# Column sums of five adjacency units taken on TensorE instead of VectorE, in a two-layer graph kernel

## The chip, the cores and the metric

One NeuronCore of a Trainium2 chip runs the whole program. The metric is the time of one execution on the device in microseconds (us), as a median over several runs. Engine names are those of the profile: PE is TensorE's matmul, PEld its weight load, DVE is VectorE, ACT is ScalarE, POOL is GpSimd, SP is SyncE, which issues most of the DMAs; SPq, DVEq are the queues of instructions ahead of an engine.

## The reference

The input is a feature matrix x (4096 x 128) and a dense stored adjacency matrix adj (4096 x 4096), both fp32. Two graph layers are added onto x, each behind a layer norm and a ReLU:

```python
def _L0_gnn_ref(input, adjacencyMatrix, W):
    d_inv_sqrt = jnp.sum(adjacencyMatrix, axis=1) ** (-0.5)
    A_norm = adjacencyMatrix * d_inv_sqrt[:, None] * d_inv_sqrt[None, :]
    h = A_norm @ input
    return h @ W.T

h = jnp.maximum(_layernorm(x, axis=-1), 0.0)
x = x + _L0_gnn_ref(h, adj, L0_gnn_W)
h = jnp.maximum(_layernorm(x, axis=-1), 0.0)
x = x + _L1_gnn_ref(h, adj, L1_gnn_W1, L1_gnn_W2, L1_gnn_b)
```

The second layer mixes 16 kernels of W2 with node weights, multiplies by adj once more, adds a bias and takes a ReLU. What matters for this change is the first layer: the degree of a row, which is the sum of a row of adj, has to be known before that row's features can enter a product.

## The kernel before, in words

The host hands in adj and its transpose adj_t. Nodes are taken in eight groups of 512 (`CH`), a group in four tiles of 128 (`G`). The program has three stages. The first (0 to 268 us in the profile) computes all degrees and multiplies the scaled features by adj_t, in 28 steps k of one tile (`feat[:, k, :]` against up to seven chunks of 512 columns, L945 to L955) and a closing part for the last group. The second mixes the 16 kernels. The third streams adj_t once more.

The first stage runs over panels q = 0 to 7, four steps each. Panel q's four feature tiles need the degrees of group q. The row sums of adj are column sums of adj_t, and they are gathered from pieces that come in at different times:

- `part` (DVE, `add_strip`, L711): a running sum over the strips of adj_t that earlier steps have loaded.
- `near` (DVE, `column_sum`, L722): the sum over the panel's units. A unit is a 512 x 512 block of adj_t, held in one of 13 buffers `slots` as 128 partitions x 4 pieces (`UJ`) of 512. `panel_places(q)` (L247) lists the units of a panel: q to q + 3, at most four (`E` = 3). DVE adds each unit in two halves of 1024 columns, `low` and `high` (L730 for the first unit, L732 and L733 for each later one), then folds 1024 to 512 (L735) and adds `part` (L737), which gives `col_sum`, 128 x 512.
- For panels 1 to 3, the far rest, from adj itself, summed by ACT with an accumulator (`natsum`, L500).

PE then turns `col_sum` into row sums: four products of a 128 x 128 tile of it (stationary) with a column of ones (moving, one column) into four columns of PSUM, `psrow` (`row_sums`, L921 to L925). An fp32 product is issued as two instructions on PE, each with a weight load of its own. DVE adds `natsum` (L745), ACT takes the root (L503), DVE makes the coefficients (L678 to L754), ACT makes the panel's feature tiles (L478), and PE goes on with the panel's four steps (L949).

The order of the work is written out by hand. On PE, `row_sums(q)` stands behind the last step of panel q - 1 for q up to 3 (L954), and inside that step, behind its second chunk, for later panels (L950). On DVE each panel is `column_sum`, `degrees`, then four `add_strip` (L776 to L781). SP's queue is in program order as well (L368 to L403): panel 1's four units are asked for early (L377), then strips 4 to 6, the far part of panel 2, strip 7 and panel 2's four units (L378 to L382). `load_strip` (L320) waits until the ring of strips has room, which is until an earlier step has been multiplied on PE and added on DVE. Units are signalled one by one by `s_panel[q % 2][i]`.

Of the kernel before, what the change touches and what calls it, by code (L numbers as in the profile page):

```python
# [5 lines left out]
P = 128  # L6
# [23 lines left out]
def group_at(p):  # L30
# [4 lines left out]
UNIT_SLOT = {(1, 1): 8, (2, 1): 9, (3, 1): 10, (4, 1): 11,  # L35
# [6 lines left out]

# [5 lines left out]

LAST_UNITS = [(1, 5), (5, 5), (3, 7), (4, 7), (7, 7), (0, 8), (2, 8), (6, 8)]
E = 3  # L50


FIRST = 4
# [7 lines left out]
def two_graph_layers(nc, x_in, adj, adj_t, w_t, w1, w2, b, out):  # L61
# [3 lines left out]
    CH = 512  # L65
    NC = N // CH
    G = CH // P
# [4 lines left out]
    UJ = 4  # L72
    NU = T // UJ
    EPS = 1e-5
    NM = NC - 1
    LATE = (E + 2) * G
    assert F == P and NC == 8 and NU == 8 and G == UJ

    with ExitStack() as ctx:
        def sb(name, shape, dtype=F32):  # L80
            return ctx.enter_context(nc.sbuf_tensor(name, shape, dtype))

        def sem(name):
            return ctx.enter_context(nc.semaphore(name))

        def alloc(stack, name, shape, dtype=F32):
            return stack.enter_context(nc.sbuf_tensor(name, shape, dtype))
# [6 lines left out]
        ones = sb("ones", [P, 2])  # L94
# [23 lines left out]
        with ExitStack() as early:  # L118
            slots = alloc(early, "slots", [P, 13, UJ * CH])
# [33 lines left out]
        with ExitStack() as early:  # L153
            part = alloc(early, "part", [P, NM * CH])
            near = alloc(early, "near", [P, 2 * CH])
            col_sum = alloc(early, "col_sum", [P, CH])
# [8 lines left out]
        psrow = ps[5][:, 0:G]  # L165
# [16 lines left out]
        s_far = [sem(f"far_landed{i}") for i in range(3)]  # L182
        s_panel = [[sem(f"panel_landed{h}{i}") for i in range(E + 1)] for h in range(2)]
        s_ring = [sem(f"strip_landed{i}") for i in range(RS)]
# [6 lines left out]
        s_rows = sem("rowsum_ready")  # L191
# [43 lines left out]
        block = ctx.enter_context(nc.Block())  # L235
        adj_u = adj_t.rearrange("(u j p) i -> u p j i", j=UJ, p=P)

        def tile(buf, t):
            return buf[:, t * P:(t + 1) * P]
# [7 lines left out]
        def panel_places(q):  # L247
            return range(q, min(q + E, NC - 1) + 1)

        def strip_runs(k):  # L250

            p = k // G
            if p == NM:
                return []
            runs = [(0, p - E - 1)] if p > E + 1 else []
            return runs + ([(p, NM)] if p < NM else [])
# [18 lines left out]
        def chunk_of(k, c):  # L275

            p, q = k // G, c + 1
            if (p, q) in UNIT_SLOT:
                return slots[:, UNIT_SLOT[p, q], (k % G) * CH:(k % G + 1) * CH]
            slot = strip_base(k)  # L280
            for a, b_ in strip_runs(k):
                if a <= c < b_:
                    return strips[:, slot + c - a, :]
                slot += b_ - a
            raise KeyError((k, c))
# [10 lines left out]
        def panel_landed(q, i):  # L296
            return 16 * sum(i < len(panel_places(r)) for r in range(2 - q % 2, q + 1, 2))

        def slot_run(first, n):
            return slots[:, first:first + n, :].rearrange("p s i -> p (s i)")  # L300
# [4 lines left out]
        def far_width(q):  # L305
            return (NC - 1 - (q + E)) * CH

        def far_of(q, t):
            n = far_width(q)
            return slot_run(FAR_SLOT[q], NC - 1 - (q + E))[:, t * n:(t + 1) * n]  # L310

# [349 lines left out]
        def _(dve):  # L661
            v = Steps(s_v)

            def then(instruction, step):
                step.inc(instruction)
                step.wait(dve)
# [55 lines left out]
            def column_sum(q):  # L722

                first = True
                for i, p in enumerate(panel_places(q)):
                    held = slots[:, UNIT_SLOT[p, q], :]
                    dve.wait_ge(s_panel[q % 2][i], panel_landed(q, i))
                    low, high = held[:, 0:2 * CH], held[:, 2 * CH:4 * CH]
                    if first:
                        then(nc.vector.tensor_tensor(near[:, :], low, high, ALU.add), v)  # L730
                    else:
                        then(nc.vector.tensor_tensor(near[:, :], near[:, :], low, ALU.add), v)  # L732
                        then(nc.vector.tensor_tensor(near[:, :], near[:, :], high, ALU.add), v)  # L733
                    first = False
                then(nc.vector.tensor_tensor(near[:, 0:CH], near[:, 0:CH], near[:, CH:2 * CH], ALU.add), v)  # L735
                dve.wait_ge(s_strip_added, q * G)
                nc.vector.tensor_tensor(col_sum[:, :], near[:, 0:CH], part[:, (q - 1) * CH:q * CH],  # L737
                                        ALU.add).then_inc(s_colsum, 1)
# [37 lines left out]
            for q in range(1, NC):  # L776
                column_sum(q)
                degrees(q)
                if q < NM:
                    for k in range(q * G, (q + 1) * G):  # L780
                        add_strip(k)  # L781
                if q == 4:
                    stats_x(2)
                    scales_x(2)
# [133 lines left out]
        def _(pe):  # L918
            pe.wait_ge(s_const, 7)

            def row_sums(q):  # L921
                pe.wait_ge(s_colsum, q)
                for t in range(G):
                    ins = nc.tensor.matmul(psrow[:, t:t + 1], tile(col_sum, t), ones[:, 0:1], start=True, stop=True)
                ins.then_inc(s_rowps, 1)  # L925

            def y_product(g, first=False, node_used=True):
# [17 lines left out]
            for k in range(NM * G):  # L945
                pe.wait_ge(s_feat, k + 1)
                pe.wait_ge(s_ring[k % RS], ring_landed(k))
                for c in range(NM):
                    ins = nc.tensor.matmul(total[c][:, :], feat[:, k, :], chunk_of(k, c), start=k == 0, stop=False)  # L949
                    if k % G == G - 1 and k // G + 1 > E and c == 1:  # L950
                        row_sums(k // G + 1)
                ins.then_inc(s_step, 1)

                if k % G == G - 1 and k // G + 1 <= E:  # L954
                    row_sums(k // G + 1)  # L955
# [91 lines left out]
            for c in range(NM):  # L1047
                for k in range(NM * G, T):
                    ins = nc.tensor.matmul(total[c][:, :], feat[:, k, :], chunk_of(k, c), start=False, stop=k == T - 1)  # L1049
# [74 lines left out]
```

## Time and profile before

| what | us |
|---|---|
| median of 3 runs | 603.22 |
| lowest, highest of them | 603.02, 608.57 |
| the profiled execution, its own time | 606.84 |
| span of the profiled execution, first to last instruction | 605.1 |
| PE busy in it | 544.7 (90%) |
| DVE busy in it | 414.0 (68%) |

The profile shows one execution. Its start times are counted from the first instruction. Within its rows, PEclk is the clock that was granted to TensorE, as a share of the full 2.4 GHz (0.50 is 1.2 GHz). The profiled execution took 3.62 us longer than the median of the runs, so a difference found in it is carried over to the median.

### The profile page before, as it was taken

The page shows a single profiled execution, that of the slowest core. Times are in us where ns is not written, and L with a number is a line of the kernel's source. Part 1 is how long each engine was busy: PE and PEld are TensorE (multiplying, and loading weights), DVE is VectorE, ACT ScalarE, POOL GpSimd, SP SyncE. Part 2 cuts the span into 40 slices and gives each one's busy share as a digit, 9 for nine tenths or more (in the row PEclk, how much of TensorE's full clock was granted, in tenths as well). Part 3 has the DMA queues.
Part 4 walks back from the last instruction along what each step waited for, and adds up shares of the span by engine and source line. Part 5 has one row for each costly group of instructions (what it writes and reads, how often), then busy time and mean ns, then how long its engine had stood idle before and what let it go on. Part 6 is the DMA issues. An engine that isn't in the chain of part 4 may idle for free.

```text
span 605.1 us, 6464 instructions
## 1 busy us (share of the span) xinstructions
PE 544.7 (90%) x1952; PEld 348.4 (58%) x1952; DVE 414.0 (68%) x750; ACT 277.4 (46%) x489; POOL 100.0 (17%) x115
## 2 busy tenths in 40 slices
PE   0954396989999999999999999898999999999997
PEld 0321242444444444557777777676787787777875
DVE  2545767959694314237678888869777877877875
ACT  4254120200101011225667668777666666666663
POOL 0000000000000000004455656789000000000000
PEclk9978599898999999999999999999999999999999
DMA  8999989999396686810000000007999999999931
GB/s 352 399 425 398 420 299 413 391 371 381 132 345 201 216 292 219 312 62 1 1 2 1 1 1 1 2 1 227 357 356 358 385 345 376 359 356 381 359 134 35
DMA packets 62044, 146.19 MB, mean 242 GB/s; under 512 B 2480, under 2 KB 8768, under 8 KB 59456
## 3 DMA queue, kind: packets, MB, share of 16 engines
q1 hardware_dynamic: 56944, 142.61, 63.8%
q10 hardware_dynamic: 5072, 3.23, 1.8%
q8 instruction: 14, 0.23, 0.1%
q14 instruction: 14, 0.11, 0.1%
HBM read 143.74 MB, written 2.10 MB: 241 GB/s over the span
## 4 chain that ended last, share of the span: by engine, by line
PE 75%; DVE 8%; DMA 8%; SPq 5%; ACT 2%; issue 2%; DVEq 0%; ACTq 0%
PE ps L949 22%; PE ps L1013 18%; PE ps L1019 10%; DMA slots<-adj_t 5%; SPq L341 4%; PE ps L1049 4%; PE ps L998 4%; PE ps L941 4%; PE ps L943 4%; PE ps L942 4%; DMA slots<-adj 3%; DVE accs L842 2%; DVE adj_lo L852 1%; PE ps L1005 1%; PE ps L936 1%
## 5 line engine op out<-in xcount | busy, mean ns | idle before, releaser
L852 DVE TENSOR_TENSOR adj_lo<-units,adj_hi 128x2048 fp32r<-128x2048 f32 x64 | 149.1, 2333 | 37.0 <-ACT adj_hi L576 37.0
L576 ACT ACTIVATE adj_hi<-units 128x2048 fp32r<-128x2048 f32 x64 | 122.8, 1922 | 61.8 <-PE ps L1019 61.8
L949 PE MATMUL ps<-strips,feat 128*128 128x512 f32 x248 | 117.5, 620 | 24.1 <-ACT feat L478 24.1
L1013 PE MATMUL ps<-adj_hi,mixed_hi 128*128 128x512 f32 x256 | 101.4, 396 | 1.2 <-ACT adj_hi L576 1.2
L949 PEld LDWEIGHTS ps<-strips,feat 128*128 128x128 f32 x248 | 49.7, 202 | 89.3 <-issue 77.3
L1013 PE MATMUL ps<-adj_hi,mixed_lo 128*128 128x512 f32 x256 | 99.9, 390 | 0.0
L430 POOL TENSOR_TENSOR accs<-accs,prods 128x512 f32<-128x512 f32 x32 | 45.4, 1418 | 318.0 <-DVE accs L842 317.7
L565 ACT ACTIVATE prods<-ps,node 128x128 f32<-128x128 f32 x256 | 69.7, 385 | 33.1 <-PE ps L943 25.6
L949 PE MATMUL ps<-slots,feat 128*128 128x512 f32 x144 | 72.2, 637 | 7.5 <-ACT feat L478 7.5
L1019 PE MATMUL ps<-adj_lo,mixed_hi 128*128 128x512 f32 x256 | 70.8, 398 | 1.3 <-DVE adj_lo L852 1.3
L720 DVE TENSOR_TENSOR part<-part,strips 128x3072 f32<-128x3072 f32 (+6 forms) x27 | 60.3, 2232 | 12.6 <-DMA strips<-adj_t 11.0
L503 ACT ACTIVATE root<-rows,zero 128x4 f32<-128x4 f32 x7 | 2.1, 297 | 123.2 <-DVE rows L747 75.2
L1013 PEld LDWEIGHTS ps<-adj_hi,mixed_hi 128*128 128x128 f32 x256 | 48.1, 188 | 17.4 <-issue 6.1
L941 PE MATMUL ps<-w_hi,h_hi 128*128 128x512 f32 x128 | 53.9, 421 | 3.9 <-DVE accs L842 3.9
L1019 PEld LDWEIGHTS ps<-adj_lo,mixed_hi 128*128 128x128 f32 x256 | 45.6, 188 | 16.4 <-DVE adj_lo L852 7.5
L1013 PEld LDWEIGHTS ps<-adj_hi,mixed_lo 128*128 128x128 f32 x256 | 48.1, 188 | 9.7
L949 PEld LDWEIGHTS ps<-slots,feat 128*128 128x128 f32 x144 | 28.3, 201 | 40.5 <-issue 32.5
L842 DVE SCALAR_TENSOR_TENSOR accs<-ps,node,prods 128x128 f32<-128x128 f32 x128 | 36.0, 344 | 22.0 <-PE ps L943 12.5
L943 PE MATMUL ps<-w_hi,h_lo 128*128 128x512 f32 x128 | 50.2, 392 | 0.0
L942 PE MATMUL ps<-w_lo,h_hi 128*128 128x512 f32 x128 | 50.0, 391 | 0.0
L842 DVE SCALAR_TENSOR_TENSOR accs<-ps,node,accs 128x128 f32<-128x128 f32 x128 | 35.8, 343 | 0.4
L941 PEld LDWEIGHTS ps<-w_hi,h_hi 128*128 128x128 f32 x128 | 24.1, 188 | 11.9 <-DVE accs L842 6.0
(103 smaller groups left out, 520.9 us busy)
## 6 DMA issues: line engine op xcount, KB each, us to landing
units<-adj_t SPq DMA_DIRECT2D x64, 1024.0 KB, 7.0
slots<-adj_t SPq DMA_DIRECT2D x25, 1024.0 KB, 13.1
slots<-adj SPq DMA_DIRECT2D x5, 2048.0 KB, 18.0
strips<-adj_t SPq DMA_DIRECT2D x4, 1792.0 KB, 16.8
strips<-adj_t SPq DMA_DIRECT2D x4, 1536.0 KB, 16.0
strips<-adj_t SPq DMA_DIRECT2D x4, 1280.0 KB, 14.5
strips<-adj_t SPq DMA_DIRECT2D x4, 1024.0 KB, 9.5
strips<-adj_t SPq DMA_DIRECT2D x8, 512.0 KB, 4.3
```

Of the source, the lines that this page charges most:

```text
L430: step.inc(nc.gpsimd.tensor_tensor(a, a, p[:, CH:2 * CH], ALU.add))
L565: ins = nc.scalar.activation(prods[:, t, k * F:(k + 1) * F], mix_bank(q, t)[:, kk * F:(kk + 1) * F], ACT.Copy, scale=node[:, par, t * K + ...
L576: nc.scalar.activation(adj_hi[u % 2][:, :], unit[u], ACT.Copy).then_inc(s_hi, 1)
L720: nc.vector.tensor_tensor(dst, dst, strip_ahead(k), ALU.add).then_inc(s_strip_added, 1)
L842: ins = nc.vector.scalar_tensor_tensor(out=acc, in0=mix_bank(q, t)[:, kk * F:(kk + 1) * F], scalar=node[:, par, t * K + k:t * K + k + 1], ...
L852: nc.vector.tensor_tensor(adj_lo[u % 2][:, :], unit[u], adj_hi[u % 2][:, :].bitcast(F32), ALU.subtract).then_inc(s_lo, 1)
L941: nc.tensor.matmul(dst, lh, rh, start=first, stop=False)
L942: nc.tensor.matmul(dst, lh, rl, start=False, stop=False)
L943: return nc.tensor.matmul(dst, ll, rh, start=False, stop=last)
L949: ins = nc.tensor.matmul(total[c][:, :], feat[:, k, :], chunk_of(k, c), start=k == 0, stop=False)
L1013: nc.tensor.matmul(out_bank[h][:, :], m, adj_hi[u % 2][:, j * CH:(j + 1) * CH], start=False, stop=False)
L1019: ins = nc.tensor.matmul(out_bank[h][:, :], tile(mixed_hi, u * UJ + j), adj_lo[u % 2][:, j * CH:(j + 1) * CH], start=False, stop=(u == NU ...
```

## The change

DVE leaves out the last units of three panels: three of four in panel 1, and one of four in panels 2 and 3 (`BY_PE`). PE sums these units itself. For each of them it takes the unit's 16 blocks of 128 x 128 as stationary operand against the column of ones and adds them up in the four columns of `psrow`, ahead of the four products with `col_sum`, which now add onto the same columns. The units' landing and, for panels 2 and 3, the reading of the row sums before are waited for by PE.

```diff
+BY_PE = {1: 3, 2: 1, 3: 1}
...
                 for i, p in enumerate(panel_places(q)):
+                    if i >= len(panel_places(q)) - BY_PE.get(q, 0):
+                        break
                     held = slots[:, UNIT_SLOT[p, q], :]
...
             def row_sums(q):
+                places = list(enumerate(panel_places(q)))
+                mine = places[len(places) - BY_PE.get(q, 0):]
+                for i, p in mine:
+                    pe.wait_ge(s_panel[q % 2][i], panel_landed(q, i))
+                    if q > 1 and i == mine[0][0]:
+                        pe.wait_ge(s_rows, q - 1)
+                    for t in range(G):
+                        for j in range(UJ):
+                            block = slots[:, UNIT_SLOT[p, q], j * CH + t * P:j * CH + (t + 1) * P]
+                            nc.tensor.matmul(psrow[:, t:t + 1], block, ones[:, 0:1],
+                                             start=i == mine[0][0] and t == 0 and j == 0, stop=False)
                 pe.wait_ge(s_colsum, q)
                 for t in range(G):
-                    ins = nc.tensor.matmul(psrow[:, t:t + 1], tile(col_sum, t), ones[:, 0:1], start=True, stop=True)
+                    ins = nc.tensor.matmul(psrow[:, t:t + 1], tile(col_sum, t), ones[:, 0:1],
+                                           start=not mine, stop=not mine or t == G - 1)
                 ins.then_inc(s_rowps, 1)
```

On PE, around the row sums of panel 1, the order before is (a product with `col_sum` is L924, a step's product L949; what an instruction waits for stands in brackets):

```order
L949 MATMUL ps<-strips,feat 128x512 [waits strip_landed3,features_ready]
L949 MATMUL ps<-strips,feat 128x512 x6
L924 MATMUL ps<-ones,col_sum 128x1 [waits column_sum_ready]
L924 MATMUL ps<-ones,col_sum 128x1 x3
L949 MATMUL ps<-slots,feat 128x512 [waits strip_landed4,features_ready]
```

and with the change (L935 is a product with a block of a unit, L939 one with `col_sum`, L965 a step's):

```order
L965 MATMUL ps<-strips,feat 128x512 [waits strip_landed3,features_ready]
L965 MATMUL ps<-strips,feat 128x512 x6
L935 MATMUL ps<-ones,slots 128x1 [waits panel_landed11]
L935 MATMUL ps<-ones,slots 128x1 x15
L935 MATMUL ps<-ones,slots 128x1 [waits panel_landed12]
L935 MATMUL ps<-ones,slots 128x1 x15
L935 MATMUL ps<-ones,slots 128x1 [waits panel_landed13]
L935 MATMUL ps<-ones,slots 128x1 x15
L939 MATMUL ps<-ones,col_sum 128x1 [waits column_sum_ready]
L939 MATMUL ps<-ones,col_sum 128x1 x3
L965 MATMUL ps<-slots,feat 128x512 [waits strip_landed4,features_ready]
```

Ahead of the four products of panel 1 there now stand 48 more, in three lots that each wait for one unit. Around panel 3, PE has with the change:

```order
L965 MATMUL ps<-strips,feat 128x512 x5
L935 MATMUL ps<-ones,slots 128x1 [waits rowsum_ready,panel_landed13]
L935 MATMUL ps<-ones,slots 128x1 x15
L939 MATMUL ps<-ones,col_sum 128x1 [waits column_sum_ready]
L939 MATMUL ps<-ones,col_sum 128x1 x3
L965 MATMUL ps<-slots,feat 128x512 [waits strip_landed4,features_ready]
```

where before the four L924 stood directly behind the step. Panel 2 has the same form. On DVE, the column sum of panel 1 before is

```order
L730 TENSOR_TENSOR near<-slots 128x1024
L732 TENSOR_TENSOR near<-near,slots 128x1024
L733 TENSOR_TENSOR near<-near,slots 128x1024
L732 TENSOR_TENSOR near<-near,slots 128x1024
L733 TENSOR_TENSOR near<-near,slots 128x1024
L732 TENSOR_TENSOR near<-near,slots 128x1024
L733 TENSOR_TENSOR near<-near,slots 128x1024
L735 TENSOR_TENSOR near<-near 128x512
L737 TENSOR_TENSOR col_sum<-near,part 128x512
```

and with the change

```order
L734 TENSOR_TENSOR near<-slots 128x1024
L739 TENSOR_TENSOR near<-near 128x512
L741 TENSOR_TENSOR col_sum<-near,part 128x512
```

so six additions of 128 x 1024 are gone from it; in panels 2 and 3 two each.

## Rows read from the trace of the kernel before

**Rows 1.** The page's head and two lines in 40 slices of 15.1 us.

```profile
span 605.1 us, 6464 instructions
...
PE   0954396989999999999999999898999999999997
...
DMA  8999989999396686810000000007999999999931
```

**Rows 2.** Chain that ended last, 48 to 134 us: start, us, what.

```profile
48.96 14.67 DMA slots<-adj_t
...
67.72 1.88 PE ps L924 x8
...
72.09 8.44 PE ps L949 x14
...
80.55 0.33 SPq L327
...
82.78 15.13 DMA slots<-adj_t
...
102.00 1.07 PE ps L924 x8
...
105.57 26.77 PE ps L949 x56
132.34 0.80 PE ps L924 x8
```

**Rows 3.** Busy time by stage: stretch, us, busy of each engine, PEclk, DMA share, GB/s.

```profile
135.60:268.10 132.50, 132.46 (x343) 61.83 (x343) 69.68 (x146) 16.45 (x40) 0.00 (x0) 0.98 0.70 248
268.10:400.00 131.90, 128.05 (x576) 96.40 (x576) 100.06 (x373) 90.14 (x297) 77.06 (x90) 1.00 0.00 1
```

**Rows 4.** Busy time and granted clock in short stretches, columns as in group 3.

```profile
53.00:54.00 1.00, 0.12 (x1) 0.00 (x0) 0.00 (x0) 1.00 (x1) 0.00 (x0) 1.00 1.04 385
...
56.00:57.00 1.00, 0.00 (x0) 0.00 (x0) 0.77 (x1) 1.00 (x1) 0.00 (x0) 0.50 1.05 387
...
69.60:72.00 2.40, 0.00 (x0) 0.00 (x0) 1.81 (x9) 0.75 (x3) 0.00 (x0) 0.50 1.08 456
...
76.00:77.00 1.00, 1.00 (x3) 0.28 (x3) 1.00 (x1) 0.00 (x0) 0.00 (x0) 0.78 1.01 401
77.00:80.00 3.00, 3.00 (x9) 1.33 (x8) 2.90 (x2) 0.20 (x1) 0.00 (x0) 1.00 0.50 198
98.00:99.00 1.00, 0.54 (x2) 0.00 (x0) 0.99 (x1) 0.00 (x0) 0.00 (x0) 1.00 1.02 430
...
103.00:104.00 1.00, 0.06 (x1) 0.00 (x0) 0.50 (x3) 0.30 (x1) 0.00 (x0) 0.88 1.03 430
...
134.00:135.00 1.00, 0.00 (x0) 0.00 (x0) 0.83 (x7) 0.00 (x0) 0.00 (x0) 0.73 0.73 150
```

**Rows 5.** Timeline of DVE in the column sums: start, us, line [idle before <-releaser].

```profile
55.54 1.23 DVE L730 TENSOR_TENSOR near<-slots 128x1024 f32<-128x1024 f32 x1 [5.31 <-DMA slots<-adj_t]
58.32 1.23 DVE L732 TENSOR_TENSOR near<-near,slots 128x1024 f32<-128x1024 f32 x1 [1.55 <-DMA slots<-adj_t]
...
63.73 1.22 DVE L732 TENSOR_TENSOR near<-near,slots 128x1024 f32<-128x1024 f32 x1 [0.21 <-DMA slots<-adj_t]
...
66.97 0.69 DVE L737 TENSOR_TENSOR col_sum<-near,part 128x512 f32<-128x512 f32 x1
...
95.31 1.23 DVE L732 TENSOR_TENSOR near<-near,slots 128x1024 f32<-128x1024 f32 x1 [0.23 <-DMA slots<-adj_t]
...
127.16 0.69 DVE L737 TENSOR_TENSOR col_sum<-near,part 128x512 f32<-128x512 f32 x1
```

**Rows 6.** L924 alone: duration ns min/median/max; then stretches: PE, PEld, PEclk.

```profile
L924 PE MATMUL ps<-ones,col_sum x56: 167/250/371, 67.7 to 233.8; 128*128 128x1 f32 x56
...
67.70:69.60 1.90, 1.86 (x8) 1.78 (x8) 0.50 1.03 433
102.00:103.10 1.10, 1.05 (x8) 0.97 (x8) 1.00 0.93 391
```

## The prediction

> **What bounds the kernel now.** I read the 40 slices first. The digits of PE are low only in the first 120 us and 9 almost all the way from there; DMA is near 9 in that first part [rows 1]. So time can be won or lost in two ways: early, where PE waits for data and for degrees, and later by anything that is put into PE's stream. The chain of waits says which event is late at each panel [rows 2]. Panel 1 waits for its last unit to land, then for DVE's tail, then for the eight L924; step 4 (72.09 to 80.53) then releases SP at 80.55, which only now asks for strip 7 and panel 2, and these land at 97.9. Panel 2 again ends with a landing, DVE's tail, L924 at 102.00. From 105.57 on the chain is PE alone: the 56 instructions of panel 2's steps, then panel 3's L924 at 132.34 with nothing between. In the rest of the first stage PE is busy 132.46 of 132.50 us, and the second stage hangs on PE too [rows 3]. I conclude that a delay of panel 1 is handed on whole: the units of panel 2 are asked for later by as much, and behind 105.57 there is no gap that could take it up. SP has not asked for anything while it waits for step 4, as DMA at half use between 77 and 80 us shows [rows 4].
>
> **What goes.** Ten additions of 1.23 us leave DVE, six, two and two [rows 5]. Their worth is not 12.3 us, only what stands behind the last landing. In panel 1 the last unit is there at 63.73 and `col_sum` is done at 67.66 (66.97 + 0.69): at most 3.9 us. In panel 2 the same tail ends at 102.00, but PE itself is busy with step 7 until 98.54 (0.54 of the slice from 98 [rows 4]): at most 3.5 us. In panel 3 `col_sum` is ready at 127.85 [rows 5] and PE comes only at 132.34: nothing. DVE's shorter sums are in time everywhere: panel 1's `col_sum` at about 58.3 (55.54 + 1.23 + two of 0.69 with gaps), panel 2's at about 99.3 (95.31, two additions, the same two folds).
>
> **What a product costs.** One product on PE is two instructions, each with a load of 128 x 128 weights, and only one column to multiply, so there is nothing under which the next load could hide. L924 is the same form, and the trace has it at both clocks [rows 6]. At 0.50 eight took 1.86 us with the longest one 0.37: (1.86 - 0.37) / 7 = 0.213 us each. At 1.00 eight took 1.05, with the median one 0.25: 0.114 us each. A unit is 16 products, 32 instructions: 6.82 us at the low clock, 3.65 at the high one. DVE took about 2.5 us for a unit.
>
> The Trainium skill (TensorE: Matmul & The Clock Gate, LDWEIGHTS) has a load take its 128 columns over 1.2 GHz, 107 ns, with no dependence on the clock granted. Our row at 1.00 agrees within 7%, our row at 0.50 has twice that; by the rule the total below would be +3.3 us, by the rows it is several times as much, and the rows decide.
>
> **Panel 1.** PE ends step 3 at 53.12 and then idles; the granted clock is 0.50 from 56 us on [rows 4]. The first unit that PE takes has landed when DVE starts on it, at 58.32 [rows 5], so PE starts there, at the low clock. It has 96 new instructions and then the eight. The later two units land 2.7 us apart, faster than PE's 6.82, so PE never waits for them. If the clock stays: 58.32 + 96 x 0.213 + 1.86 = 80.63, where before the eight ended at 69.58. That is 20.45 of new work, of which 9.40 lie in the time in which PE idled: **+11.05 us**. Queued behind it on PE are steps 4 to 7; behind step 4 SP's queue with strip 7, panel 2 and what follows; behind the row sums DVE's `degrees` and its four additions of strips.
>
> Does the clock stay? In every restart of this trace it rose within dense L949: at 72.09 PE starts at the low clock and it is up within the slice from 76, mean 0.78 [rows 4]. L924 shows no rise: it ran at 0.50 in panel 1 and the 2.4 us behind it are at 0.50. It doesn't seem to hold the clock either: in panel 3 eight stood directly behind L949 and the clock fell within 134 to 135 us, about 2 us after the last L949 ended, while in panel 2 PE idled 3.5 us and it fell only within 103 to 104 [rows 4], 5 us after. I take the low clock for all of panel 1. The restart in step 4 begins cold before and after, and I set no difference.
>
> The Trainium skill (TensorE: Matmul & The Clock Gate, What's actually happening) says that activity releases the throttle and idling brings it back. If a stream of loads with one-column products counts as activity, panel 1 would cost +2.7 us instead of +11.05. No row here has such a stream longer than eight; this is rival one.
>
> **Panel 2.** Step 7 and the landing of the last unit move together with SP's request, both by 11.05. Relative to that PE ends step 7 at 98.54, does 32 x 0.114 = 3.65 and the eight in 1.05: 103.24 against 103.05 before. DVE's tail is replaced by PE's own work of the same length: **+0.2 us**. With the low clock for all of it: 32 x 0.213 + 1.86 - 4.51 = +4.2 us, the upper bound.
>
> **Panel 3.** Here PE is the chain and 32 instructions are put into it: +3.65 at the high clock. If it falls about 2 us after the last L949, as it did there, some 2.4 of the 4.6 us run at half speed, 2.4 us more; in panel 2 it held to the end. I take half, **+4.85 us**. All at the low clock: 32 x 0.213 + 1.86 - 0.80 = +7.9, the upper bound; 3.65 the lower.
>
> **Sum.** 11.05 + 0.2 + 4.85 = 16.1 us. The profiled execution, 606.84, would become 622.9; its median counterpart, 603.22, becomes **619.3 us**. The bounds with the low clock in all of panel 1 are 11.05 + 0.2 + 3.65 = +14.9 and 11.05 + 4.2 + 7.9 = +23.1. The cold restarts may each shift by about 1 us with where the clock rises, so the own range is 614 to 626.4.
>
> **Rivals.**
> 1. The products raise the clock in panel 1, as L949 did in step 4, whose stretch at the low clock was 4.35 us (72.09 to about 76.4 [rows 4]). The same stretch holds 20 instructions and the other 84 go at 0.114: 58.32 + 4.35 + 9.6 = 72.3, +2.7. With +0.2 and +3.65 the sum is +6.6: 609.8 us. For it: PE is in fact never idle there. Against it: the rows above.
> 2. The loads have one price at either clock, near the 0.107 us of the skill. Then panel 1 ends at 58.32 + 104 x 0.107 + 0.15 = 69.6, level; panel 2 -0.1, panel 3 +3.4: 606.5 us, which is no change. Against it is the 0.50 row of L924.
> 3. Not slower but faster: in a long row the loads overlap one another, which eight in a row with a fresh semaphore wait could hide from us. With p us for an instruction, panel 1 changes by 104 p - 11.1 (but no less than 40 p - 5.7, since the last unit lands at 63.73), panel 2 by 40 p - 4.4, panel 3 by 32 p. All three together cross zero at p = 0.088. At p = 0.05 DVE's tail is really gone: -3.7, -2.4, +1.6, so 598.7 us. Against it: L924's 0.114 is already a pipelined figure of seven intervals.
> 4. The delay is made, but taken up later. That needs a wait behind 105.57 that is not PE's own, and the 132.46 of 132.50 us leave none: 603 to 608 us.
>
> **How the numbers follow.** The forecast has 0.80, rival 1 0.10, rival 2 0.05, rival 3 0.03, rival 4 0.02. The range must reach rival 1 below, and the low clock in every panel above: 609 to 626.4 us. One per cent is 6.0 us, about what a measurement of this kernel can tell from no change. Faster by over 1%: rival 3, 0.03. Within 1%: rivals 2 and 4 and a little of the first, 0.08. Slower: 0.89.
>
> **What would show it.** Right: panel 1's one-column products run from about 58.3 to 80.6 with the clock at 0.50 throughout, 0.213 us each; step 4 starts near 83, panel 2's units are asked for near 92, the low use of DMA from 77 us lasts some 11 us longer; panel 2's row sums end 4.7 us after step 7; panel 3's products add at least 3.65 us between step 11 and the wait for features; PE is dense from there and the first stage ends some 16 us later, the later stages being as long as before. Wrong: the clock at 1.00 before panel 1's products end, spacings under 0.1 us, a panel 2 whose units land at the old time, or a later stage that is shorter.

## The result, and the profile after

The change makes the kernel slower: 624.93 us as a median of 4 runs (620.90 to 626.75), a ratio of 1.0327 to the kernel before (95% interval 1.0249 to 1.0406). The forecast was 619.3 us, slower. Profiled execution against profiled execution, on which its sum was made, the difference is 623.54 - 606.84 = 16.7 us where 16.1 were worked out. The parts that make up this difference are not all those of the forecast, as the rows show.

The chain of waits of the changed kernel, from panel 1 to panel 4 (start us, us, what). L935 is a product with a block of a unit, L939 one with `col_sum`, L965 a step's product, L343 SP's request of a panel's units:

```profile
58.55 20.64 PE ps L935 x96
79.20 1.72 PE ps L939 x8
...
83.41 9.34 PE ps L965 x14
92.77 0.33 SPq L329
...
95.07 16.33 DMA slots<-adj_t
111.45 5.16 PE ps L935 x32
116.61 1.72 PE ps L939 x8
...
120.83 25.72 PE ps L965 x56
146.54 3.47 PE ps L935 x32
150.01 0.91 PE ps L939 x8
...
153.41 22.20 PE ps L965 x46
```

In panels 1 and 2, where before DVE's tail stood in the chain [rows 2, 5], PE's own products now stand in it, 96 and 32 of them; in panel 3, where nothing stood between the steps and the row sums, there are now 32. DVE's sum of panel 1 is long ready (start us, us, line):

```profile
57.80 0.69 DVE L741 TENSOR_TENSOR col_sum<-near,part 128x512 f32<-128x512 f32 x1
```

It is done at 58.49 and used at 79.1. The granted clock in these stretches (us, busy PE, PEld, DVE, ACT, POOL, then PEclk, DMA share, GB/s):

```profile
58.00:60.00 2.00, 1.45 (x7) 1.45 (x7) 0.49 (x1) 1.07 (x2) 0.00 (x0) 0.50 1.04 383
...
75.00:80.00 5.00, 5.00 (x25) 5.00 (x25) 0.00 (x0) 0.00 (x0) 0.00 (x0) 0.50 0.74 296
...
84.00:86.00 2.00, 2.00 (x3) 0.66 (x2) 2.00 (x1) 2.00 (x5) 0.00 (x0) 0.50 0.01 4
...
110.00:113.00 3.00, 2.32 (x16) 1.55 (x14) 1.28 (x2) 0.00 (x0) 0.00 (x0) 1.00 0.99 413
113.00:116.00 3.00, 3.00 (x18) 3.00 (x18) 0.00 (x0) 0.00 (x0) 0.00 (x0) 0.58 1.03 434
...
148.00:150.00 2.00, 2.00 (x21) 2.00 (x20) 0.00 (x0) 0.00 (x0) 0.00 (x0) 1.00 0.85 263
```

PE and PEld are busy all the time from 58.55 and yet the clock stays at 0.50 for the whole of panel 1. An instruction takes 20.64 / 96 = 0.215 us there and 3.47 / 32 = 0.108 us in panel 3, at 1.00. DMA stands still at 84 us, since SP waits for step 4. Set beside the chain of before [rows 2], the delay builds up so:

| event | before | after | delay |
|---|---|---|---|
| panel 1's row sums end | 69.60 | 80.92 | 11.3 |
| SP asks for strip 7, behind step 4 | 80.55 | 92.77 | 12.2 |
| panel 2's last unit has landed | 97.91 | 111.40 | 13.5 |
| panel 2's row sums end | 103.07 | 118.33 | 15.3 |
| step 11 ends | 132.34 | 146.55 | 14.2 |
| panel 3's row sums end | 133.14 | 150.92 | 17.8 |
| the span's end | 605.1 | 621.7 | 16.6 |

Of the 17.8 us, 1.2 come back behind panel 3's row sums: 0.6 in the steps that follow at once (22.20 us for 46 instructions, 22.80 before) and 0.6 in the second stage. But for that, the delay up to there is the delay of the kernel.

### The profile page after: what moved, and what is told of

Read it like the earlier page. It is cut to its first block, busy times and chain, and to the rows that moved or that the text cites. A ratio compares the mean times of both kernels' runs of the same rounds, so it can differ in the third digit from the quotient of the medians.

```text
span 621.7 us, 6771 instructions
## 1 busy us (share of the span) xinstructions
PE 574.5 (92%) x2112; PEld 378.2 (61%) x2112; DVE 401.6 (65%) x740; ACT 277.3 (45%) x489; POOL 99.9 (16%) x115
## 4 chain that ended last, share of the span: by engine, by line
PE 77%; DMA 9%; DVE 8%; ACT 2%; issue 2%; SPq 1%; DVEq 0%; ACTq 0%
PE ps L965 23%; PE ps L1029 18%; PE ps L1035 9%; DMA slots<-adj_t 8%; PE ps L935 5%; PE ps L1065 4%; PE ps L1014 4%; PE ps L957 3%; PE ps L959 3%; PE ps L958 3%; DVE accs L846 2%; DVE adj_lo L856 1%; PE ps L1021 1%; DMA slots<-adj 1%; PE ps L939 1%
## 5 line engine op out<-in xcount | busy, mean ns | idle before, releaser
L965 PE MATMUL ps<-strips,feat 128*128 128x512 f32 x248 | 118.1, 623 | 23.7 <-ACT feat L480 23.7
L965 PEld LDWEIGHTS ps<-strips,feat 128*128 128x128 f32 x248 | 49.5, 201 | 89.0 <-issue 77.8
L965 PE MATMUL ps<-slots,feat 128*128 128x512 f32 x144 | 71.4, 631 | 7.5 <-ACT feat L480 7.5
L965 PEld LDWEIGHTS ps<-slots,feat 128*128 128x128 f32 x144 | 28.3, 201 | 40.5 <-issue 32.5
L935 PE MATMUL ps<-ones,slots 128*128 128x1 f32 x160 | 29.4, 320 | 5.9 <-DMA slots<-adj_t 5.9
```

The source lines that it names most:

```text
L935: nc.tensor.matmul(psrow[:, t:t + 1], block, ones[:, 0:1], start=i == mine[0][0] and t == 0 and j == 0, stop=False)
```

## The experiments

All were built from these two kernels. A ratio is against the kernel before, run beside it on the same chip.

**The change once more.**

> The change itself once more, for its spread and its granted clock: 620 to 627 us, longer where the mean granted clock is lower. The first time it was 21.5 us above before by medians but 16.7 us by the two profiled executions; if that gap is only where the clock happens to rise and fall, it shrinks or grows here.

Measured: 623.24 us (620.42 to 627.09), ratio 1.030 (1.0253 to 1.0347). The kernel before, run 11 times beside it, has 605.97, which is 17.3 us less; the first comparison had set the change against a low 603.38. Within these runs the longest, 627.09, has a mean granted clock of 0.951 and the shortest, 620.42, one of 0.961, as expected. In its profiled execution, the shortest, the clock held through panel 2's products, in which it fell the first time:

```profile
109.87 3.73 PE ps L935 x32
113.60 1.54 PE ps L939 x8
```

**One panel at a time.** `BY_PE` was cut to one panel in each of three kernels:

```diff
-BY_PE = {1: 3, 2: 1, 3: 1}
+BY_PE = {1: 3}
```

and likewise `{2: 1}` and `{3: 1}`.

> Only panel 1's three units on PE. My theory (the products cost a weight load each at the clock granted, 0.213 us at 0.50, and stand on the path): the 96 instructions run from about 58.5 to 79 us at 0.50, panel 1's row sums end some 11.3 us later than before, and that is handed on: 11 to 13 us in the whole time, about three quarters of the change's. The rival (the delay is one of transfers, because panel 2 and its strips are asked for later and collide) expects that panel 1 alone gives the full 16 to 21 us. Products that cost nothing expect 0 or a gain of up to 3.9 us.

> Only panel 2's last unit on PE. My theory: 32 instructions behind step 7, at 1.00 as long as the clock holds, in place of DVE's tail: +0.2 us if it holds, up to +4.2 us if it falls within them; in the whole change this panel lost 3.0 us (0.7 of them a landing that PE waited for). So 0 to +4 us. The rival by which only late transfers count expects no change at all, since panel 1 is as before and nothing is asked for later until step 8.

> Only panel 3's last unit on PE. My theory: the column sum has long been ready and PE has no gap, so the 32 instructions are added whole: +3.5 us if the clock holds, up to +6 us if it falls within them. A theory by which TensorE's products replace DVE's work one for one expects no change.

Measured: panel 1 alone 616.47 us, ratio 1.0165 (1.0121 to 1.0209); panel 2 alone 606.59, 1.0011 (0.9982 to 1.004); panel 3 alone 610.77, 1.0089 (1.0056 to 1.0123); before beside them 606.18. In us these are 10.0 (7.3 to 12.7), 0.7 (-1.1 to 2.4) and 5.4 (3.4 to 7.5). That they add up to the 16.1 of the forecast means no more than these intervals allow. The rival by which late transfers make the whole delay falls, because panel 3, which asks for nothing late, is slower by itself (its row sums add 3.58 us in the chain), and panel 1 alone gives 10 and not 16 to 21 us. In the chain of the kernel with panel 1 alone the row sums of panel 3 follow at once on the steps again:

```profile
58.68 20.64 PE ps L935 x96
...
95.00 16.28 DMA slots<-adj_t
111.38 1.24 DVE near L736
...
119.75 26.13 PE ps L965 x56
145.87 0.80 PE ps L939 x8
149.17 20.01 PE ps L965 x46
```

The 10.0 us lie below the 11 to 13 that were expected, and the chain shows why for its execution. Panel 1's row sums end 11.4 us later than before and panel 3's 13.5, but the span ends only 10.1 later. Of what comes back, 2.8 us lie in the 46 instructions behind panel 3's row sums, which took 22.80 before. PE waits there 2.5 us for features in both kernels. Before, the clock had fallen when the steps began (first two lines); with panel 1 alone it held (last two):

```profile
135.64 22.80 PE ps L949 x46
135.50:137.00 1.50, 1.36 (x2) 0.84 (x3) 1.50 (x1) 1.25 (x4) 0.00 (x0) 0.50 1.05 407
...
145.00:150.00 5.00, 2.49 (x13) 1.58 (x12) 2.73 (x9) 1.67 (x5) 0.00 (x0) 1.00 0.58 180
150.00:154.00 4.00, 4.00 (x11) 1.72 (x10) 3.79 (x3) 0.27 (x1) 0.00 (x0) 1.00 1.05 396
```

The profiled executions with panel 2 alone and with panel 1's last unit alone have the same 20.01 us. So the time of one panel holds, beside the price of its products, what the clock does at that place, 2.8 us in these executions. Why it held there no run shows. In the chain with panel 2 alone the row sums of panel 2 take 6.32 us from the end of step 7, 1.8 more than before, though the time shows only 0.7.

**The last unit of panel 1 alone**, `BY_PE = {1: 1}`.

> Panel 1's last unit alone on PE. My theory: PE can start only at the landing, 63.7 us, and takes 32 x 0.213 + 1.86 = 8.7 us at the low clock, where DVE's tail and the eight took 5.9: +2.8 us, all of it handed on, so +2 to +5 us with the restarts. A price of 0.114 (clock risen) would give a gain of 0.4 us; a price per unit that is a third of panel 1's 11.3 us would give +3.8 us.

Measured: 610.39 us, ratio 1.0046 (1.0014 to 1.0078), which is 2.8 us (0.8 to 4.7). The ten runs spread from 605.7 to 612.65; the profiled one, 605.95, is among the short ones, with the 2.8 us given back behind panel 3. Its chain starts at the landing and takes 8.71 us, as priced:

```profile
49.17 14.68 DMA slots<-adj_t
63.89 6.99 PE ps L935 x32
70.88 1.72 PE ps L939 x8
```

The row sums end at 72.60, 3.0 us later than before. So even the one unit behind which DVE's whole tail goes is dearer on PE. The price is 32 instructions at 0.218; the 3.0 us in the chain speak against a third of what three units cost (3.8), which the time alone can't tell from it. The first two units of the change cost PE's time alone, since DVE's additions of them were hidden by the landings.

**Two units in panel 3**, `BY_PE = {1: 3, 2: 1, 3: 2}`.

> The change with two of panel 3's units on PE instead of one. My theory: another 32 instructions without any gap for them: +3.5 us over the change at 1.00, up to +6.8 us if the clock falls in between. A theory by which panel 3's products hide behind something expects no difference from the change.

Measured: 629.32 us, ratio 1.0401 (1.0353 to 1.0448); the change beside it 623.24, so 6.1 us more. In the chain the 64 instructions and the eight take 10.69 us where the change took 4.38:

```profile
144.07 8.97 PE ps L935 x64
153.04 1.72 PE ps L939 x8
```

```profile
145.00:150.00 5.00, 5.00 (x42) 5.00 (x41) 0.00 (x0) 0.00 (x0) 0.00 (x0) 0.89 0.96 317
150.00:154.00 4.00, 4.00 (x21) 4.00 (x20) 0.00 (x0) 0.00 (x0) 0.00 (x0) 0.50 1.05 394
```

The second fence is the granted clock of that stretch in the same kernel. PE is busy without a break, coming from dense steps, and the clock falls while it works.

**A warm start for panel 1.** Six products of 512 columns with the identity, whose result nobody reads, stand between step 3 and the units' products of the change:

```diff
+            def keep_busy(n):
+                for _ in range(n):
+                    nc.tensor.matmul(ps[5][:, :], ident[:, :], xs[:, 28 * P:32 * P], start=True, stop=True)
...
+                if k == G - 1:
+                    pe.wait_ge(s_x[0], 16)
+                    keep_busy(3)
+                    pe.wait_ge(s_panel[1][0], 16)
+                    keep_busy(3)
                 if k % G == G - 1 and k // G + 1 <= E:
                     row_sums(k // G + 1)
```

> The change with six products of 512 columns, whose result nobody reads, on PE between step 3 and panel 1's units, so that the clock is 1.00 when the units' products begin. My theory (these products do not hold the clock): the first of them run at 0.114 us, then the clock falls within 2 to 5 us and the rest take 0.213: panel 1's products end 2 to 5 us earlier than with the change, by about 77 us, and the whole time is 2 to 5 us below the change's. The rival (they do hold it, and only the cold start was the fault): all 96 at 0.114, about 70 us, and some 9 us below the change's time.

Measured: 618.53 us, ratio 1.019 (1.0146 to 1.0234); the change beside it 623.24, so 4.7 us less. Panel 1's row sums end at 76.40 us, 4.5 earlier than with the change. The products begin at 58.70 at the high clock; of their records eleven touch the us from 60, and once the clock has fallen as many touch two us (columns as above):

```profile
60.00:61.00 1.00, 1.00 (x11) 1.00 (x11) 0.00 (x0) 0.00 (x0) 0.00 (x0) 1.00 1.03 381
...
63.00:64.00 1.00, 1.00 (x10) 1.00 (x10) 0.00 (x0) 0.00 (x0) 0.00 (x0) 0.92 1.05 430
64.00:66.00 2.00, 2.00 (x11) 2.00 (x11) 0.00 (x0) 0.00 (x0) 0.00 (x0) 0.50 0.99 418
66.00:76.00 10.00, 10.00 (x48) 10.00 (x49) 0.00 (x0) 0.00 (x0) 0.00 (x0) 0.50 1.00 417
```

The clock of panel 1 is thus not a matter of the cold start alone: begun at 0.50 it did not rise under these products, and begun at 1.00 it fell under them, 5 us after they began. The theory that all 96 go at the high clock, some 9 us less, is ruled out.

**The gaps filled, without the change.** The clock costs the kernel before too: its eight L924 of panel 1 and the first part of steps 4, 8 and 12 ran at 0.50. Here DVE does its sums as before, and PE gets the same products that nobody reads in the gaps of panels 1 to 3:

```diff
+                if k == G - 1:
+                    pe.wait_ge(s_x[0], 16)
+                    keep_busy(3)
+                    for i in range(E + 1):
+                        pe.wait_ge(s_panel[1][i], 16)
+                        keep_busy(3)
+                if k == 2 * G - 1:
+                    keep_busy(3)
                 if k % G == G - 1 and k // G + 1 <= E:
                     row_sums(k // G + 1)
+                    pe.wait_ge(s_rows, k // G + 1)
+                    keep_busy(2)
```

> The kernel before, with DVE's column sums, and products of 512 columns whose result nobody reads on PE in the gaps of panels 1 to 3: between step 3 and the row sums of panel 1, behind step 7, and behind the row sums of panels 1 to 3 while features are awaited. If the clock is what the gaps cost: panel 1's eight products at 1.00 save 0.9 us, and steps 4, 8 and 12 begin at 1.00 and save 2.2, 2.5 and 2.8 us (half of the 4.35, 5.0 and 5.7 us which they ran at 0.50): 8.4 us less than before, 595 us, if nothing else is late. If the clock falls all the same, or if the extra products run into the features' arrival: no change, or up to 2 us more.

Measured: 600.89 us, ratio 0.990 (0.9867 to 0.9933), about 1% faster than the kernel before, 5 us by the medians and 6 by the ratio, but not 8.4. The clock had still fallen ahead of step 4:

```profile
69.30:72.40 3.10, 2.92 (x5) 1.32 (x6) 2.53 (x9) 1.51 (x5) 0.00 (x0) 0.68 1.02 432
```

With four instead of three products behind the last landing,

```diff
-                        keep_busy(3)
+                        keep_busy(4 if i == E else 3)
```

> The kernel with the gaps filled, with four instead of three products behind panel 1's last landing, since the clock fell there at about 70 us and step 4 began at 0.50. If that gap was the cause: step 4 begins at 1.00 and the time is 1 to 2 us less than with the gaps filled the first time, 599 us. If the clock falls all the same in the gap behind panel 1's row sums: no difference.

Measured: 600.09 us, ratio 0.9897 (0.9867 to 0.9928). The difference between the two versions is within their intervals. The profile of this one shows the whole of the expected gain; its chain, and the clock of the same stretch as just above:

```profile
67.69 1.07 PE ps L928 x8
...
71.25 6.29 PE ps L953 x14
...
99.08 1.07 PE ps L928 x8
...
102.65 24.30 PE ps L953 x56
126.95 0.80 PE ps L928 x8
130.25 20.01 PE ps L953 x46
```

```profile
69.30:72.40 3.10, 2.83 (x7) 1.05 (x6) 2.89 (x8) 1.65 (x4) 0.00 (x0) 1.00 1.02 432
```

Against before [rows 2] panel 1's eight take 0.8 us less, step 4 takes 2.15 less, steps 8 to 11 take 2.5 less, and the 46 instructions behind panel 3 take 2.8 less; the span is 596.8 against 605.1. That profiled execution (598.63 us) is the shortest of six, and the median gives 6.3 us by the ratio.

**Half a unit.** The idea of the change with less of it: PE takes 8 of the 16 products of the last unit of panels 1 and 2, DVE its first half, side by side.

```diff
-                        then(nc.vector.tensor_tensor(near[:, :], near[:, :], high, ALU.add), v)
+                        if not (q in (1, 2) and i == E):
+                            then(nc.vector.tensor_tensor(near[:, :], near[:, :], high, ALU.add), v)
...
+                half = q in (1, 2)
+                if half:
+                    pe.wait_ge(s_panel[q % 2][E], panel_landed(q, E))
...
+                        for j in range(UJ // 2, UJ):
```

> The kernel before, with PE taking only the second half (8 products, 16 instructions) of the last unit of panels 1 and 2 and nothing in panel 3, so that PE and DVE work side by side behind the last landing. By my prices: panel 1 on PE 63.9 + 16 x 0.213 + 1.86 = 69.2 us against 69.6 before, panel 2 bound by DVE's tail which is one addition of 1.23 shorter: -0.4 and -1.2, together -1.6 us, 0.3%. By the theory that any work on PE is only delay, +1 to +4 us.

Measured: 604.91 us, ratio 0.9984 (0.9961 to 1.0008): no difference that the measurement can tell. It is compatible with the 1.6 us and not with a loss of 1 us or more. The chain shows both parts as priced, 16 instructions at 0.50 in panel 1 and DVE's shorter tail in panel 2:

```profile
63.69 3.58 PE ps L931 x16
67.27 1.72 PE ps L935 x8
...
97.11 1.24 DVE near L732
98.37 0.70 DVE near L736
99.10 0.70 DVE col_sum L738
99.84 1.07 PE ps L935 x8
```

**Both together**, the gaps filled and half a unit on PE:

> Both: the gaps filled and the second half of the last unit of panels 1 and 2 on PE, its products in place of the filling behind the last landing. At the high clock panel 1's 16 instructions take 1.8 us beside DVE's one addition of 1.23 and its two folds: -1.2 us in each of the two panels, 598 us, and the sum of the other two gains if they are independent. Since these products did not hold the clock, it may fall ahead of panel 1's row sums: then no better than the gaps filled alone.

Measured: 600.57 us, ratio 0.9903 (0.9876 to 0.9931), no better than the filling alone. The two gains don't add. In the chain the unit's products stand where wide products stood behind the last landing, the clock falls behind panel 1's row sums, and the filling there runs past the features' arrival (3.49 us in place of 1.98).

## Why the prediction was right, and the terms that were off, point by point

- **Panel 1 on the path, at the low clock.** Forecast +11.05 us, measured +11.3, of which 0.2 is a landing that came later. The price of 0.213 us was 0.215, and the start at the second unit's landing held. This was the largest term, and panel 1 alone gives 10.0 us in the time.
- **The delay is handed on whole.** SP's request moved with step 4, and PE was busy but for short waits behind panel 3. The forecast saw no gap behind 105.57 us that could take a delay up. There is one: the wait for features behind panel 3's row sums, in which the clock may fall or hold. The steps behind it gave back 0.6 us in this execution and 2.8 with panel 1 alone. The second stage was 0.6 us shorter, where the forecast had it as long as before. The cold restarts, for which no difference was set, went either way: step 4 took 0.9 us longer than before and steps 8 to 11 took 1.05 less.
- **Panel 2: the term that failed.** It said +0.2 us, because the clock would hold through PE's products. It fell within them (0.58 in the stretch from 113 us), and from step 7's end at 110.77 to 118.33 it took 7.56 us where before it took 4.5: +3.0. Of these 0.7 is PE waiting for the unit, the rest the clock. The bound of +4.2 held it. The clock did not fall there in every execution: in the change's second profile the 32 products took 3.73 us with the clock at 1.00. Panel 2 alone gave +1.8 in the chain and 0.7 us in the time.
- **Landings of panel 2.** They were to move with the request. They came another 1.2 us late, 16.33 us in the chain where before it was 15.13. The cause was not tried; what the kernels share that have it stands in the last section.
- **Panel 3.** Forecast +4.85 with half of a fall of the clock; in this execution the clock held and it was +3.58. With two units it fell, as forecast for one. Panel 3 alone gave 5.4 us. So the two terms on the clock were off in opposite ways, by 2.8 and by -1.3. With the restarts (0.9 and -1.05) and the 1.2 that came back, errors of about +4 and -3.5 us stand in a sum that is off by 0.5: that it came so close is luck, but for panel 1's term, which is two thirds of it.
- **The carry-over to the median.** The three runs shown of before had a median of 603.22 us; 11 to 21 runs in each of the later comparisons had 606 to 607. The time of the kernel before goes with its mean granted clock, 603.2 to 603.9 at 0.974, 605.0 to 607.4 at 0.966, 607.7 to 609.0 at 0.961 to 0.963. We take this to be where in the gaps the clock rises and falls, which the profiles show to differ from one execution to the next. Much of the distance between 619.3 and 623 to 625 is likely this and not a missing term: the change's own runs go from 620.4 at 0.961 to 627.1 at 0.951.
- **The rivals.** The clock that rises (rival 1) is ruled out by 0.50 throughout panel 1 and by the warm start. One price of the loads at either clock (rival 2) is ruled out by 0.215 against 0.108. A lower price in a long row (rival 3) is ruled out by the same figures: 0.215 and 0.108 in long rows stand against 0.213 and 0.114 for eight. A delay taken up later (rival 4) came to 1.2 us of 17.8, and to 3.4 of 13.5 with panel 1 alone: a part, not the whole.
- **What the price is made of.** The forecast took the weight load to set it. The columns do not: in the kernel before, four products of 128 columns (L936), eight instructions of the same form at 1.00, take 0.111 us each, as much as those of one column.

```profile
245.28 0.89 PE ps L936 x8
```

Whether the load or another cost that every instruction has sets the price, no run here separates.

Of the two rules that the prediction weighed: the Trainium skill (TensorE: Matmul & The Clock Gate, LDWEIGHTS) gives 107 ns for a load. The trace, by the time from one instruction to the next, agrees in panel 3 with 108 and disagrees in panel 1 with 215, at half the clock. The rule that activity releases the throttle (the Trainium skill, TensorE: Matmul & The Clock Gate, What's actually happening) is borne out in step 4, where the clock rose from 0.50 to 1.00 under L965, and not in panel 1: under L935 it stayed at 0.50 there and fell in the warm start, however busy the profile shows PE.

## What to carry to other kernels

An idle engine is not a free one: the price of work on TensorE is that at the clock which it has after idling, and a product with a column of ones cost as much here as one with 128 columns (0.108 and 0.111 us an instruction at 1.00). Count what stands behind the last landing before you move work; here that was 3.9 us of the ten that DVE's sums of panel 1 took, and PE needed 7.0 us for the unit that landed last. Where TensorE restarts cold on the path, wide products into a free bank in the gaps gave more (a ratio of 0.99) than the one division of the sums that was tried (0.9984, not told from no change).

The time of a kernel that restarts cold in several places holds some us that depend on where the clock falls. Read a term's price in the chain of its own stretch as well as in the whole time.

## What the runs showed of the hardware that was not expected

- The clock fell from 1.00 to 0.50 while PE and PEld were busy without a break: at 63 to 64 us in the kernel with the warm start, 5 us into the one-column products, and at 145 to 150 us in that with two units in panel 3. The forecast had put this at half in panel 3 and at nothing in panel 2, where it happened too.
- Behind panel 3's row sums PE waits 2.5 us. The clock fell in this wait before, and held at 1.00 with panel 1 alone, with panel 2 alone and with panel 1's last unit alone. The 46 instructions behind it took 22.80 us in the first and 20.01 in the others.
- Panel 2's last unit came 16.28 to 16.40 us after SP's request (by the chain) in every kernel with three units of panel 1 on PE, and 14.94 to 15.18 us in the others in whose chain it stands. DMA had all but stood still for 8 us or more ahead of the request in the first and for less than 6 us in the others. Whether that is the cause was not tried.
